# New instruction orders for five engines and new PSUM banks in an attention and mixture-of-experts kernel on Trainium2

### Which function is being tuned?

```
n   = layernorm(x)
q   = n @ Wq.T + bq;  k = ctx @ Wk.T + bk;  v = ctx @ Wv.T + bv      # 16 heads of 32
p   = softmax(q k^T / sqrt(32))
x   = x + (p v) @ Wo.T + bo
n   = layernorm(x)
logits = n @ Wg.T + bg
top_gates, top_idx = top_k(logits, 2);  g = softmax(top_gates)
h   = gelu(n W1[e]^T)                  # erf gelu, e over 8 experts
x   = x + sum over the two chosen e of g_e * 2 * (h_e W2[e]^T)
```

### Which lines change?

The same units stand in other places in all five texts, and the banks of TensorE's units are others. S, which alternated between banks 0 and 2 throughout, now also takes banks 4 and 6. At the end of batch 2's attention, S:2.28 to S:2.31 and SUM:2.13 to SUM:2.15 stand between the B and MX units of batch 3. At the start, VectorE takes the statistics of x (ST) first, the loads of x stand ahead of those of the context, and TensorE has XT before Kb. Three waits are added: XTh of batch 1 waits for the Q products of batch 0, Vc of batches 2 and 3 for the last PV of the batch two before (it read the same v_buf), and the first X2 for all outputs of the batches before. No instruction that computes is added or taken away. The diff, cut to the stretches spoken of and the waits:

```diff
 PE_ORDER = """
-Ka:0.0@7 Kb:0.0@7 XT:0.0@6 Ka:0.1@5 XT:0.1@4 XT:0.2@7 XT:0.3@6 Kb:0.1@5 Qa:0.0@4 Qb:0.0@4 Qa:0.1@7 B:0.0@0
-Qb:0.1@7 Qa:0.2@6 Ka:0.2@5 B:0.1@0 Ka:0.3@4 Qb:0.2@6 B:0.2@0 Kb:0.2@5 Kb:0.3@4 B:0.3@0 Va:0.0@7 Va:0.1@6 B:0.4@0
...
-S:0.1@2 S:0.2@0 XT:1.0@7 XT:1.1@5 Kb:1.3@4 S:0.3@2 PV:0.0@6 S:0.4@0 S:0.5@2 MT:0.1@7 PV:0.1@6 S:0.6@0 XT:1.2@5
-S:0.7@2 PV:0.2@6 S:0.8@0 S:0.9@2 PV:0.3@6 S:0.10@0 XT:1.3@7 S:0.11@2 PV:0.4@4 S:0.12@0 DEN:0.0@5 S:0.13@2
...
-S:2.25@2 S:2.26@0 Qa:3.1@5 S:2.27@2 Qa:3.2@4 B:3.0@0 DEN:2.2@6 Qb:3.1@5 Qb:3.2@4 B:3.1@0 Qa:3.3@6 Qb:3.3@6
-B:3.2@0 PV:2.10@7 PV:2.11@7 PV:2.12@5 B:3.3@0 PV:2.13@5 Ka:3.2@7 Ka:3.3@4 B:3.4@0 Kb:3.2@7 Kb:3.3@4 B:3.5@0
-OP:2.0@7 B:3.6@0 OP:2.1@4 B:3.7@0 B:3.8@0 MT:3.0@6 B:3.9@0 S:2.28@0 S:2.29@2 S:2.30@0 S:2.31@2 PV:2.14@5 S:3.0@0
-S:3.1@2 PV:2.15@5 S:3.2@0 PV:3.0@6 B:3.10@0 DEN:2.3@5 B:3.11@0 OP:2.2@5 B:3.12@0 PO:2.0@7 PO:2.1@4 PO:2.2@5
-B:3.13@0 OP:2.3@7 PO:2.3@7 S:3.3@2 S:3.4@0 S:3.5@2 PV:3.1@6 S:3.6@0 S:3.7@2 PV:3.2@6 S:3.8@0 PV:3.3@6 B:3.14@0
...
+Ka:0.0@1 XT:0.0@4 XT:0.1@5 Ka:0.1@2 XT:0.2@6 XT:0.3@3 Kb:0.0@1 Kb:0.1@2 Qa:0.0@6 Qb:0.0@6 Qa:0.1@4 B:0.0@0
+Qb:0.1@4 Qa:0.2@5 B:0.1@0 Qb:0.2@5 Ka:0.2@7 B:0.2@0 Kb:0.2@7 Va:0.0@6 B:0.3@0 Vb:0.0@6 Va:0.1@5 B:0.4@0 Vb:0.1@5
...
+XT:1.2@7 Kb:1.2@4 S:0.1@0 S:0.2@2 Ka:1.3@5 S:0.3@6 Kb:1.3@5 S:0.4@2 S:0.5@0 PV:0.0@7 XT:1.3@6 S:0.6@4 S:0.7@0
+S:0.8@2 PV:0.1@7 MT:0.1@5 PV:0.2@7 S:0.9@4 S:0.10@0 S:0.11@2 PV:0.3@7 PV:0.4@4 S:0.12@0 S:0.13@2 S:0.14@6
...
+S:2.19@0 S:2.20@4 PV:2.8@7 S:2.21@2 S:2.22@0 DEN:2.1@6 PV:2.9@7 S:2.23@2 S:2.24@4 S:2.25@0 Qa:3.0@6 S:2.26@2
+Qb:3.0@6 S:2.27@4 B:3.0@0 PV:2.10@7 Qa:3.1@4 B:3.1@0 PV:2.11@7 DEN:2.2@6 Ka:3.2@7 B:3.2@0 Qb:3.1@4 Kb:3.2@7
+B:3.3@0 Qa:3.2@6 Qb:3.2@6 B:3.4@0 Ka:3.3@7 B:3.5@0 Kb:3.3@7 S:2.28@4 B:3.6@0 Qa:3.3@4 S:2.29@6 B:3.7@0 Qb:3.3@4
+PV:2.12@6 S:2.30@2 PV:2.13@6 MT:3.0@1 S:2.31@4 B:3.8@0 PV:2.14@6 S:3.0@4 OP:2.0@7 B:3.9@0 S:3.1@4 PV:2.15@6
+S:3.2@4 B:3.10@0 OP:2.1@4 DEN:2.3@5 B:3.11@0 OP:2.2@5 PV:3.0@6 B:3.12@0 PO:2.0@7 PO:2.1@4 B:3.13@0 PO:2.2@5
+OP:2.3@7 S:3.3@0 S:3.4@2 PO:2.3@7 S:3.5@0 S:3.6@4 PV:3.1@6 S:3.7@0 S:3.8@2 PV:3.2@6 PV:3.3@6 B:3.14@0 S:3.9@4
...
 DVE_ORDER = """
-PKl:0.0 CTl:0.0 CTl:0.1 CTl:0.2 CTl:0.3 ST:0.0 ST:0.1 ST:0.2 ST:0.3 MO:0.0 BI:0.0 PQl:0.0 Kl:0.0 XTl:0.0 XTl:0.1
-XTl:0.2 XTl:0.3 Kl:0.1 SL:0.0 MX:0.0 Ql:0.0 Ql:0.1 MX:0.1 MX:0.2 Ql:0.2 MX:0.3 Kl:0.2 MX:0.4 Kl:0.3 MX:0.5
...
-SUM:2.5 SCd:2.0 SUM:2.6 SUM:2.7 XTl:3.3 SUM:2.9 SCd:2.1 SUM:2.10 SUM:2.11 Ql:3.0 MX:3.0 SCd:2.2 MX:3.1 Ql:3.1
-MX:3.2 Ql:3.2 MX:3.3 SUM:2.13 MX:3.4 Kl:3.2 MX:3.5 Kl:3.3 MX:3.6 Ql:3.3 MX:3.7 NG:3.0 MX:3.8 MX:3.9 SUM:2.14
-SUM:2.15 MX:3.10 SCd:2.3 MX:3.11 MX:3.12 X1:2.0 X1:2.1 MX:3.13 X1:2.2 X1:2.3 S2:2.0 S2:2.1 S2:2.2 M2:2.0 S2:2.3
...
+ST:0.0 ST:0.1 ST:0.2 BI:0.0 ST:0.3 MO:0.0 PKl:0.0 CTl:0.0 CTl:0.1 CTl:0.2 CTl:0.3 PQl:0.0 XTl:0.0 XTl:0.1
+XTl:0.2 XTl:0.3 Kl:0.0 Kl:0.1 Ql:0.0 MX:0.0 MX:0.1 Ql:0.1 MX:0.2 Ql:0.2 SL:0.0 MX:0.3 Kl:0.2 MX:0.4 ST:1.0
...
+MX:3.2 Ql:3.1 MX:3.3 Kl:3.2 MX:3.4 Ql:3.2 MX:3.5 Kl:3.3 MX:3.6 MX:3.7 Ql:3.3 NG:3.0 SUM:2.13 MX:3.8 SUM:2.14
+MX:3.9 SUM:2.15 MX:3.10 SCd:2.3 MX:3.11 MX:3.12 X1:2.0 X1:2.1 MX:3.13 S2:2.0 S2:2.1 X1:2.2 M2:2.0 X1:2.3 S2:2.2
...
 SP_ORDER = """
-LK:0.0 LC:0.0 LC:0.1 LC:0.2 LC:0.3 LX:0.0 LX:0.1 LX:0.2 LX:0.3 LI:0.0 LQ:0.0 LB:0.0 LK:0.1 LQ:0.1 LK:0.2 LQ:0.2
+LK:0.0 LX:0.0 LX:0.1 LX:0.2 LB:0.0 LX:0.3 LC:0.0 LC:0.1 LK:0.1 LC:0.2 LS:0.0 LI:0.0 LQ:0.0 LK:0.2 LC:0.3 LQ:0.1
...
@@ -558,6 +558,8 @@
                     act.activation(ctxT_hi[:, n, :], ctx_buf[:, n, :], ACT.Copy).then_inc(ctxT_hi_s.sem, 1)
                 elif kind == "XTh":
                     act.wait_ge(xT_ps.sem, xT_ps.at(b, n + 1))
+                    if b == 1:
+                        act.wait_ge(q_ps.sem, q_ps.at(0, DT))
                     if b >= 2:
                         act.wait_ge(w1_ps.sem, w1_ps.at(b - 2, DT))
                         act.wait_ge(logit_ps.sem, logit_ps.at(b - 2, 1))
@@ -585,6 +587,8 @@
                     act.wait_ge(v_ps.sem, v_ps.at(b, n + 1))
                     if b == 1:
                         act.wait_ge(weight_lo["o"].sem, 1)
+                    if b >= 2:
+                        act.wait_ge(pv_done.sem, pv_done.at(b - 1, 0))
                     act.activation(v_buf[b % 2][:, n, :], bank_at("Va", b, n), ACT.Copy, scale=UNW)\
                        .then_inc(v_ready.sem, 1)
                 elif kind == "MR":
@@ -875,6 +879,8 @@
                        .then_inc(gh32_s.sem, 1)
                 elif kind == "X2":
                     dve.wait_ge(w2_ps.sem, w2_ps.at(b, n + 1))
+                    if n == 0:
+                        dve.wait_ge(out_ready.sem, out_ready.at(b, 0))
                     dve.scalar_tensor_tensor(out=x_home[b][:, n, :], in0=bank_at("W2a", b, n), scalar=SCALING * UNW,
                                              in1=x_home[b][:, n, :], op0=ALU.mult, op1=ALU.add)\
                        .then_inc(out_ready.sem, 1)
```

More of the change, by code:

```diff
@@ L35 @@
[L35 to L44, removed]
@@ new lines @@
+S:0.8@2 PV:0.1@7 MT:0.1@5 PV:0.2@7 S:0.9@4 S:0.10@0 S:0.11@2 PV:0.3@7 PV:0.4@4 S:0.12@0 S:0.13@2 S:0.14@6
+PV:0.5@4 DEN:0.0@5 S:0.15@0 S:0.16@2 PV:0.6@4 S:0.17@0 S:0.18@6 Qa:1.0@3 S:0.19@0 PV:0.7@4 PV:0.8@2 S:0.20@6
+S:0.21@4 S:0.22@0 Qb:1.0@3 S:0.23@6 PV:0.9@2 DEN:0.1@5 PV:0.10@2 PV:0.11@2 S:0.24@6 Qa:1.1@5 B:1.0@0 S:0.25@6
+Qb:1.1@5 DEN:0.2@7 S:0.26@0 S:0.27@4 PV:0.12@7 B:1.1@0 S:0.28@4 Qa:1.2@6 S:0.29@4 Qb:1.2@6 S:0.30@2 S:0.31@0
+Va:2.0@4 Vb:2.0@4 Va:2.1@5 Vb:2.1@5 B:1.2@0 PV:0.13@7 DEN:0.3@6 PV:0.14@7 PV:0.15@7 B:1.3@0 Qa:1.3@6 Qb:1.3@6
@@ new lines @@
+B:1.4@0 OP:0.0@4 PO:0.0@4 B:1.5@0 OP:0.1@5 PO:0.1@5 OP:0.2@7 PO:0.2@7 B:1.6@0 OP:0.3@5 PO:0.3@5 Va:2.2@4 B:1.7@0
+T:0.0@7 Vb:2.2@4 Va:2.3@5 MT:1.0@4 B:1.8@0 Vb:2.3@5 T:0.1@6 Ka:2.0@7 B:1.9@0 Kb:2.0@7 T:0.2@6 Ka:2.1@5 B:1.10@0
+Kb:2.1@5 T:0.3@6 Ka:2.2@4 B:1.11@0 Kb:2.2@4 W1a:0.0@7 LG:0.0@6 S:1.0@2 S:1.1@0 W1b:0.0@7 W1a:0.1@2 W1b:0.1@2
+GT:0.0@3 W1a:0.2@6 GB:0.0@2 GB:0.1@3 GB:0.2@0 W1b:0.2@6 W1a:0.3@7 W1b:0.3@7 GB:0.3@5 B:1.12@0 W2a:0.0@4 S:1.2@6
+W2a:0.1@5 B:1.13@0 W2b:0.0@4 S:1.3@6 W2b:0.1@5 B:1.14@0 W2a:0.2@6 S:1.4@4 W2b:0.2@6 B:1.15@0 S:1.5@4 W2a:0.3@7
@@ new lines @@
+PV:1.0@5 W2b:0.3@7 S:1.6@0 Ka:2.3@4 S:1.7@2 S:1.8@0 Kb:2.3@4 PV:1.1@5 S:1.9@0 S:1.10@6 S:1.11@2 PV:1.2@5
+DEN:1.0@1 PV:1.3@5 PV:1.4@7 MT:1.1@1 S:1.12@2 S:1.13@4 S:1.14@0 PV:1.5@7 S:1.15@2 S:1.16@4 PV:1.6@7 S:1.17@0
+S:1.18@2 PV:1.7@7 S:1.19@4 PV:1.8@0 S:1.20@2 S:1.21@6 S:1.22@4 PV:1.9@0 S:1.23@2 DEN:1.1@1 S:1.24@4 S:1.25@6
+S:1.26@2 PV:1.10@0 PV:1.11@0 S:1.27@4 XT:2.0@1 PV:1.12@6 Ka:3.0@7 XT:2.1@2 S:1.28@4 XT:2.2@1 Kb:3.0@7 S:1.29@2
+PV:1.13@6 S:1.30@0 S:1.31@4 XT:2.3@2 DEN:1.2@3 PV:1.14@6 PV:1.15@6 Qa:2.0@1 Qb:2.0@1 Qa:2.1@4 DEN:1.3@5 B:2.0@0
@@ new lines @@
+Qb:2.1@4 Qa:2.2@5 Qb:2.2@5 B:2.1@0 Qa:2.3@6 Qb:2.3@6 B:2.2@0 OP:1.0@4 PO:1.0@4 B:2.3@0 OP:1.1@5 PO:1.1@5
+OP:1.2@6 B:2.4@0 PO:1.2@6 OP:1.3@5 PO:1.3@5 Va:3.0@6 B:2.5@0 T:1.0@4 Va:3.1@5 Vb:3.0@6 B:2.6@0 Vb:3.1@5 Va:3.2@6
+T:1.1@5 B:2.7@0 Vb:3.2@6 Ka:3.1@4 T:1.2@6 T:1.3@5 MT:2.0@7 B:2.8@0 Kb:3.1@4 Va:3.3@6 B:2.9@0 LG:1.0@7 S:2.0@4
+Vb:3.3@6 S:2.1@0 S:2.2@2 W1a:1.0@4 W1b:1.0@4 B:2.10@0 GT:1.0@6 W1a:1.1@5 W1b:1.1@5 GB:1.0@6 GB:1.1@4 B:2.11@0
+W1a:1.2@7 W1a:1.3@6 GB:1.2@5 B:2.12@0 W1b:1.2@7 W1b:1.3@6 B:2.13@0 GB:1.3@4 W2a:1.0@7 W2a:1.1@6 S:2.3@4 B:2.14@0
@@ new lines @@
+W2b:1.0@7 W2b:1.1@6 S:2.4@2 PV:2.0@4 S:2.5@6 B:2.15@0 W2a:1.2@5 S:2.6@6 W2b:1.2@5 S:2.7@2 W2a:1.3@6 XT:3.0@0
+W2b:1.3@6 XT:3.1@1 S:2.8@2 PV:2.1@4 PV:2.2@4 MT:2.1@7 PV:2.3@4 XT:3.2@0 S:2.9@2 S:2.10@4 DEN:2.0@6 S:2.11@2
+S:2.12@0 XT:3.3@4 PV:2.4@5 S:2.13@2 S:2.14@6 PV:2.5@5 S:2.15@2 S:2.16@0 S:2.17@6 PV:2.6@5 PV:2.7@5 S:2.18@2
+S:2.19@0 S:2.20@4 PV:2.8@7 S:2.21@2 S:2.22@0 DEN:2.1@6 PV:2.9@7 S:2.23@2 S:2.24@4 S:2.25@0 Qa:3.0@6 S:2.26@2
+Qb:3.0@6 S:2.27@4 B:3.0@0 PV:2.10@7 Qa:3.1@4 B:3.1@0 PV:2.11@7 DEN:2.2@6 Ka:3.2@7 B:3.2@0 Qb:3.1@4 Kb:3.2@7
@@ new lines @@
+S:3.15@0 PV:3.6@4 DEN:3.0@5 S:3.16@6 S:3.17@2 PV:3.7@4 S:3.18@0 LG:2.0@5 S:3.19@2 S:3.20@0 W1a:2.0@7 S:3.21@2
+PV:3.8@6 PV:3.9@6 S:3.22@2 DEN:3.1@1 PV:3.10@6 S:3.23@2 S:3.24@4 S:3.25@0 W1b:2.0@7 S:3.26@4 S:3.27@2 W1a:2.1@0
+W1b:2.1@0 PV:3.11@6 GT:2.0@1 DEN:3.2@2 PV:3.12@1 GB:2.0@3 GB:2.1@6 S:3.28@4 W1a:2.2@0 S:3.29@2 W1b:2.2@0
+PV:3.13@1 S:3.30@4 S:3.31@6 OP:3.0@2 GB:2.2@6 GB:2.3@3 PV:3.14@1 PV:3.15@1 DEN:3.3@5 OP:3.1@4 W2a:2.0@7 OP:3.2@0
+PO:3.0@2 PO:3.1@4 PO:3.2@0 OP:3.3@2 PO:3.3@2 W1a:2.3@4 W1b:2.3@4 W2a:2.1@0 W2a:2.2@5 T:3.0@4 T:3.1@1 W2a:2.3@6
@@ L69 @@
+T:3.2@2 W2b:2.0@7 T:3.3@1 W2b:2.1@0 W2b:2.2@5 LG:3.0@3 W2b:2.3@6 W1a:3.0@2 W1b:3.0@2 W1a:3.1@4 W1b:3.1@4
+GT:3.0@7 W1a:3.2@0 GB:3.0@4 GB:3.1@3 GB:3.2@2 GB:3.3@5 W1b:3.2@0 W1a:3.3@7 W1b:3.3@7 W2a:3.0@0 W2a:3.1@1
+W2a:3.2@3 W2b:3.0@0 W2b:3.1@1 W2b:3.2@3 W2a:3.3@4 W2b:3.3@4
 """
 ACT_ORDER = """
-PKh:0.0 CTh:0.0 CTh:0.1 CTh:0.2 CTh:0.3 PQh:0.0 PKh:0.1 PKs:0.1 PQh:0.1 PQs:0.1 PKh:0.2 Kh:0.0 NM:0.0 NM:0.1
-NM:0.2 XTh:0.0 NM:0.3 XTh:0.1 XTh:0.2 XTh:0.3 PQh:0.2 Kh:0.1 PKh:0.3 PQh:0.3 SM:0.0 Qh:0.0 PQs:0.2 PQs:0.3
@@ new lines @@
```

(20 more changed lines are left out.)

112 lines of the change are left out of this document (37 added, 75 removed).

### Where does the old version spend its time?

The page is one execution under the profiler, slowest core; times in us unless marked ns, Lnnn a source line. Parts: engine busy times, 40 slices in busy tenths (PEclk is TensorE's granted clock), DMA queues, the critical chain, the costliest instruction groups (busy, mean ns, idle before and its releaser), DMA issues.

```text
span 518.3 us, 7345 instructions; the slowest of 8 cores (513.6 to 518.3 us)
## 1 busy us (share of the span) xinstructions
PE 468.2 (90%) x2676; PEld 175.7 (34%) x2676; DVE 400.9 (77%) x428; ACT 291.4 (56%) x396; POOL 220.1 (42%) x213
## 2 busy tenths in 40 slices
...
GB/s 213 265 130 241 195 126 1 3 61 117 86 1 16 47 1 155 30 122 1 63 86 37 3 0 62 51 32 43 19 22 102 0 1 1 1 2 0 41 43 81
DMA packets 30307, 32.43 MB, mean 63 GB/s; under 512 B 5424, under 2 KB 21936, under 8 KB 30272
## 3 DMA queue, kind: packets, MB, share of 16 engines
...
...
## 4 chain that ended last, share of the span: by engine, by line
PE 59%; DVE 19%; issue 7%; ACT 6%; POOL 5%; DMA 1%; SPq 1%; DVEq 0%; ACTq 0%; POOLq 0%
PE banks L886 14%; PE banks L887 13%; PE banks L888 13%; DVE shared L828 9%; PE banks L1011 5%; PE banks L1021 5%; DVE maxima L812 5%; PE banks L990 4%; POOL ln_tmp L454 3%; ACT shared L630 3%; PE banks L1029 2%; PE banks L1044 1%; DMA shared<-wk_t 1%; PE banks L952 1%; DVE den_blocks L836 1%
## 5 line engine op out<-in xcount | busy, mean ns | idle before, releaser
L812 DVE TENSOR_REDUCE maxima<-banks 128x4 f32<-128x2048 f32 x64 | 146.4, 2287 | 37.1 <-PE banks L990 36.4
L630 ACT ACTIVATE shared<-banks 128x1024 f32<-128x1024 f32 x128 | 126.0, 1022 | 32.2 <-PE banks L1011 31.5
L828 DVE TENSOR_TENSOR shared<-shared 128x2048 f32<-128x2048 f32 x48 | 121.6, 2533 | 16.4 <-ACT shared L630 10.7
L1011 PE MATMUL banks<-q_stack,k_stack 97*128 97x512 f16 x256 | 75.2, 401 | 6.3 <-DVE maxima L812 3.9
L492 POOL TENSOR_TENSOR o_buf<-den_blocks,o_buf 128x512 f32<-128x512 f32 x16 | 29.3, 1830 | 98.4 <-DVE den_blocks L841 82.5
L1021 PE MATMUL banks<-shared,v_buf 128*32 128x512 f32 x512 | 69.9, 641 | 0.9 <-ACT q_buf L667 0.8
L454 POOL TENSOR_TENSOR ln_tmp<-ln_tmp,minus_half 128x2 f32<-128x2 f32 (+1 forms) x36 | 16.4, 458 | 64.9 <-DVE ln_tmp L714 63.0
L1011 PEld LDWEIGHTS banks<-q_stack,k_stack 97*128 97x128 f16 x256 | 20.7, 100 | 67.3 <-ACT shared L630 33.6
L496 POOL TENSOR_TENSOR o_lo<-o_buf,o_hi 128x512 f16<-128x512 f32 x16 | 27.7, 1734 | 21.5 <-ACT o_hi L645 21.5
L990 PE MATMUL banks<-k_buf,q_buf 32*128 32x512 f16 x256 | 26.5, 400 | 9.3 <-DVE maxima L812 7.7
L886 PE MATMUL banks<-ctxT_hi,wk_hi 128*128 128x512 f16 x64 | 26.5, 414 | 8.4 <-DVE ctxT_lo L792 8.4
...
## 6 DMA issues: line engine op xcount, KB each, us to landing
...
```

Source lines behind the costliest of these rows:

```text
L630: act.activation(probs(s)[:, 2 * pr:2 * pr + 2, :], banks[:, bank:bank + 2, :], ACT.Exp, scale=EXP_SCALE).then_inc(exp_done.sem, 1)
L812: dve.tensor_reduce(maxima[:, HT * g:HT * g + HT, qt], banks[:, bank:bank + HT, :], AX_X, ALU.max)\
L828: dve.tensor_tensor(probs(TT * g), probs(TT * g), probs(n), ALU.add).then_inc(sum_s.sem, 1)
L1011: last = pe.matmul(banks[:, bank + j, :], k_stack[0:STACK + 1, h, P * kt:P * kt + P], q_stack[0:STACK + 1, h, :], start=True, stop=True)
```

### How fast was the old version?

| | before |
|---|---|
| time, median of 3 | 516.35 us |
| profiled execution's own time, read as its span | 518.3 us, the span of its slowest core (cores 513.6 to 518.3) |
| TensorE busy | 468.2 us (90%) |
| VectorE busy | 400.9 us (77%) |
| ScalarE busy | 291.4 us (56%) |
| GpSimd busy | 220.1 us (42%) |
| mean granted TensorE clock of that core | 0.945 |
| chain that ended last | TensorE 59%, VectorE 19%, issue 7%, ScalarE 6%, GpSimd 5% |
| MX (line 812) | 64 instructions, 2287 ns each, 146.4 us |
| EX (line 630) | 128 instructions, 1022 ns each, 126.0 us |
| SUM (line 828) | 48 instructions, 2533 ns each, 121.6 us |

### What was expected?

TensorE, busy for 90% of the span, was taken as the bound, with only idle time and slow clock recoverable: 516.35 - 8.9 - 2 - 1 = 504.4, plus about 0.6 us for new small holes, gives 505 us, range 491 to 519.

### Did it help?

Run time went down by 6.7%.

The changed kernel took 483.7 us, the median of 4 runs (482.31 to 486.81), against 519.09 us of the kernel before (also the median of 4 runs, 515.71 to 522.43; three of them have the median 516.35 given above). The ratio is 0.933 with a 95% interval of 0.926 to 0.940, so the kernel is 6.7% faster, by 35.4 us. A run in which the cores of one die work at a lower clock takes some per cent longer, and such runs are left out of all numbers here. The slowest core of the profiled run spans 482.4 us (477.1 to 482.4 over the cores); the run itself took 484.15 us.

A forecast was written before the change was run, and what follows sets the result against it.

The forecast's parts named there:

- what the crossing could give: Where batch 3's maxima meet batch 2's end: at most about 13.3 us fillable by either engine, 8.9 us counted.
- the discount: Only two thirds of the 13.3 us fillable where batches 2 and 3 meet were counted, 8.9 us.
- the three slices: Slices of 12 us where batches 2 and 3 meet; VectorE too is idle, for 3.9, 3.7 and 5.9 us.
- the slice in which VectorE was full: First of four slices where batches 2 and 3 meet: TensorE idle 4.1 us, but a new order can't help.
- the largest holes are all that counts: TensorE's largest holes lie where batch 3's maxima meet batch 2's end, 18.8 us idle together in four slices.
- Clock: Slice at clock 0.50 with 7.65 us of matmuls: 2 of 3.8 us counted, as the clock fell after idling.
- Banks: New lists put S:2.28 to S:2.31 between the B units and spread S over more banks; no separate size.
- Start: First 25 us, TensorE idle for 14.9: loads limit it, so moving them brings perhaps 1 us.
- The waits added: Three waits guard buffers whose readers stand far ahead, and cost nothing.
- The other side: Lists laid for wrong durations leave in-order engines behind late units: 528.6 us; chance of slower by over 2% 0.10.

### Why was the prediction wrong?

The prediction was 505 us with a range of 491 to 519; the kernel took 483.7 us. The direction was right; the gain was 35.4 us where 11.4 us were forecast (14.1 us, counted from the 519.09 us that the kernel before took in the end).

The main cause of the gain is that units no longer stand behind a late one in lists that each engine works through in order, which the new banks make possible; it shows most where the maxima of batch 3 meet the end of batch 2. The stretch in which they meet took 69.3 us instead of 88.0 us for the same work of TensorE. With the new lists and banks in this stretch alone the kernel took 504.5 us against 518.9, 14.4 us less. With all the new lists, but the score units back on two pairs of banks, the stretch took 87.5 us, nearly as before (other units displaced by this crowd banks 4 to 7, and the run can't tell their part).

- **Term mis-sized: what the crossing could give.** The prediction counted two thirds of 13.3 us in which both TensorE and VectorE were idle, 8.9 us, and 2 us of clock. The stretch gave 18.7 us; changed by itself it took 14.4 us off the kernel's time. The step that failed is the discount: VectorE was idle for 16.0 us in the whole stretch and is now idle for 1.6 us, so 14.4 us were filled and not 8.9. Of the difference, 4.4 us are the third that was written off for no shown reason; the rest lies in small gaps outside the three slices, which were set aside with the slice in which VectorE was full (11.46 of 12 us). Besides, VectorE was busy for 4.8 us less between these points, mostly because one of its sums fell outside them, which was not in the sum either. With the score units there on banks apart from those of the maxima (all but one of them), almost all of VectorE's idle time in the stretch was filled.
- **Step that failed: the largest holes are all that counts.** The end of batch 0 with batch 1's attention gained 8.8 us (7.5 to 7.9 against runs without a clock of 0.81 there) and was not in the sum at all. The kernel before has a wait of 3.91 us there, before the first transpose of batch 2's tokens. With these transposes moved a few score units later that stretch became 4 to 5 us shorter; the same kernel had four transposes of the crossing moved too, which gained nothing there, and took 516.0 us against 520.0.
- **Clock.** The prediction counted 2 us for the stretch at clock 0.50, as lost beside the idle time. With the holes filled by 62 matmuls that nobody reads, which kept the clock at 1.00 through the 14 us that had been at 0.52 and left 6.8 of 30.7 us at half clock, the kernel became 3.5 us faster. So what the half clock cost by itself is a small part. TensorE's busy time fell by 17.6 us in the changed kernel, but some of that can come from 50.4 us at a clock of 0.81 in the profiled run of the kernel before (6.0 us in the changed kernel's), which the filled holes don't bear on. The Trainium skill, TensorE: Matmul & The Clock Gate, Terms, puts the penalty at the throttled time times one less the ratio, which is an estimate of about 15 us for the three half-clock stretches of 6.8, 13.7 and 10.2 us from 220 us on in the records of the slowest core. The measurement decides: it was 3.5 us for 23.9 of these 30.7 us. That other engines set the pace there is how the waits read; it is not shown.
- **Banks.** The prediction named the new banks in passing. They are a condition: with the new orders and the scores back on two pairs of banks the kernel took 1.042 of the time of before, with the old orders and banks laid anew (in another way than the changed kernel's) 1.015, with both new 0.933. And where a score unit was moved up in the old banks, to stand right behind a unit of the maxima, it waited 2.40 us for its bank. The Trainium skill, PSUM — Partial Sum Buffer, Engine vs sequencer instructions, says that matmuls start and complete in program order and that the other engines' queues are strict FIFO. The traces agree: in the kernel before, the score unit waited 2.41 us for a bank under reading, and ScalarE and VectorE stood idle for 5.97 and 3.10 us in turn.
- **Start.** The prediction gave it 1 us, as the loads limit it. In five other runs with the old lists up to there (the unit BO:0.0) this part took 55.8 to 56.9 us, against 54.5 us in the changed kernel: 1 to 2 us, so the size held (59.5 us in the kernel before itself, with 20.2 us at a clock of 0.81). The loads are as dense as before in the first 25 us, with a DMA share of 0.70 and 0.95. What it missed is that the loads' list matters later: with SyncE's list alone put back the changed kernel took 510.5 us, 27 us more, of which one wait of VectorE for the next x was 18.4 us.
- **The waits added.** The prediction held them free. No run takes one away, since the new orders need them, so this wasn't tried.
- **The other side.** The rival, that lists laid for wrong durations would leave each engine behind a late unit, did not come for the change, but it is just what partly changed lists did: three VectorE units, each one place later than TensorE's list wants, cost 7.5 us of one stretch, and new VectorE work on an old load list 12 us.

What stays open is the rest. The crossing and batch 1's attention together, with the load list, gave 17 us (0.967 of before) out of 35. Against that kernel the changed one is 1 to 5 us faster in each of six stretches. How much of this is seams in the partial lists and how much is the new order's own gain in these stretches can't be told from the runs. GpSimd's new list was never put back alone, and VectorE's sums took 115.6 us instead of 121.6 us in all for a reason that no run isolates.
